# Reordering the steps of a software-pipelined decoder: filler work behind the scores, ACT's exponentials first

**Profiler page.** One profiled execution on the slowest core, in us unless ns is written; L12 is line 12 of the kernel. 1 busy time (PEld: TensorE's weight loads), 2 busy tenths in 40 slices (PEclk: granted clock), 3 DMA queues, 4 the chain that ended last, 5 costly groups with the idle time before them and its releaser, 6 DMA issues.

```text
span 1942.5 us, 51744 instructions
## 1 busy us (share of the span) xinstructions
PE 1821.8 (94%) x15608; PEld 1431.9 (74%) x15608; DVE 1401.1 (72%) x5605; ACT 1335.8 (69%) x4530; POOL 930.6 (48%) x1933
## 2 busy tenths in 40 slices
PE   4999999999999999999999999999999999999986
PEld 3777777777777777777777777777777777777764
DVE  5778777677787667877767887766877677766654
ACT  2667776666777766777666777666777666677752
POOL 2444554444555444555444555444455544444522
PEclk8999999999999999999999999999999999999997
DMA  6000100100010010010010010010010000000000
GB/s 168 34 2 2 47 2 2 35 15 2 14 34 2 2 49 2 2 46 2 2 49 2 2 46 2 2 49 2 2 46 2 2 15 1 2 2 2 1 2 11
DMA packets 52948, 34.18 MB, mean 18 GB/s; under 512 B 21552, under 2 KB 50096, under 8 KB 51888
## 3 DMA queue, kind: packets, MB, share of 16 engines
q1 hardware_dynamic: 52656, 30.64, 6.0%
HBM read 30.11 MB, written 0.52 MB: 16 GB/s over the span
## 4 chain that ended last, share of the span: by engine, by line
PE 64%; DVE 16%; ACT 11%; issue 7%; POOL 1%; DVEq 1%; DMA 0%; SPq 0%; ACTq 0%; POOLq 0%
PE scores L493 18%; PE att L549 14%; ACT probs L744 10%; PE q_ps L518 8%; PE turned L529 7%; DVE scores L865 7%; PE proj L592 4%; PE out_ps L568 4%; DVE min_u L865 3%; DVE v L930 2%; PE proj L621 2%; PE proj L616 2%; PE proj L583 1%; PE proj L596 1%; PE proj L601 1%
## 5 line engine op out<-in xcount | busy, mean ns | idle before, releaser
L1125 POOL TENSOR_SCALAR probs<-probs,row_inv 128x256 f32<-128x256 f32 x1536 | 723.0, 488 | 917.5 <-DVE row_inv L875 917.5
L744 ACT ACTIVATE probs<-scores,min_u 128x256 f32<-128x256 f32 x1536 | 705.3, 475 | 36.7 <-DVE min_u L865 14.8
L764 ACT ACTIVATE q_hi<-q_ps 128x256 fp32r<-128x256 f32 (+1 forms) x384 | 188.4, 491 | 432.2 <-PE q_ps L518 432.2
L865 DVE CUSTOM_DVE_ANT_0 scores<-scores,neg_self 128x256 f32<-128x256 f32 x768 | 303.5, 456 | 229.3 <-PE scores L493 223.9
L865 DVE CUSTOM_DVE_ANT_0 scores<-scores,neg_cross 128x256 f32<-128x256 f32 x768 | 303.1, 457 | 186.2 <-PE scores L493 185.3
L529 PE MATMUL turned<-ident,probs 128*128 128x128 f32 x3072 | 400.8, 274 | 0.0
L529 PEld LDWEIGHTS turned<-ident,probs 128*128 128x128 f32 x3072 | 350.6, 141 | 0.5
L744 ACT ACTIVATION_READ_ACCUMULATOR probs<-scores,min_u 128x1 f32 x1536 | 318.8, 208 | 0.0
L880 DVE COPY probsT<-turned 128x512 f32<-128x512 f32 x384 | 257.2, 670 | 2.2 <-PE turned L529 2.2
L752 ACT ACTIVATE probsT<-turned 128x512 f32<-128x512 f32 x384 | 235.0, 612 | 2.0 <-PE turned L529 1.7
L886 DVE TENSOR_TENSOR q_lo<-q_ps,q_hi 128x256 fp32r<-128x256 f32 (+1 forms) x384 | 211.0, 550 | 10.4 <-ACT q_hi L764 10.4
(11 more groups left out here) (189 smaller groups left out, 3330.1 us busy)
## 6 DMA issues: line engine op xcount, KB each, us to landing
w_qkv<-in_sa_kv SPq DMA_DIRECT2D x6, 1024.0 KB, 6.4
w_qkv<-in_sa_q SPq DMA_DIRECT2D x6, 512.0 KB, 3.8
w_o<-in_sa_ow SPq DMA_DIRECT2D x6, 512.0 KB, 4.0
cw<-in_ca_qT SPq DMA_DIRECT2D x6, 512.0 KB, 6.2
cw<-in_ca_ow SPq DMA_DIRECT2D x6, 512.0 KB, 7.5
cw<-in_ca_kvT SPq DMA_DIRECT2D x24, 128.0 KB, 4.1
w_up<-in_ff_w SPq DMA_DIRECT2D x6, 256.0 KB, 2.8
w_down<-in_ff_w SPq DMA_DIRECT2D x6, 256.0 KB, 3.3
```

The lines of the kernel that those rows point to most:

```text
L744: e = nc.scalar.activation(probs[:, slot, r, :], scores[:, j, r, :], ACT.Exp, bias=min_u[:, slot, r:r + 1], scale=-1.0, accum_out=row_sum[ ...
L764: nc.scalar.activation(q_hi[:, s % 4, 0:n, :], q_ps[:, 0:n, :], ACT.Copy).then_inc(q_hi_taken, 1)
L865: d = nc.vector.tensor_tensor_reduce(out=scores[:, j, r, :], in0=scores[:, j, r, :], in1=neg_cross[:, b, :] if cross else neg_self[:, b, r ...
L1125: g = nc.gpsimd.tensor_scalar(probs[:, slot, r, :], probs[:, slot, r, :], row_inv[:, slot, r:r + 1], 1.0, ALU.mult, ALU.mult)
```

**Starting point.**

- median of 3 runs (lowest to highest): 1942.26 us (1941.11 to 1942.4)
- the profiled execution's own time, its span: 1944.28 us, 1942.5 us
- busy share PE, DVE, ACT, POOL: 94%, 72%, 69%, 48%
- mean granted TensorE clock: 0.983
- chain that ended last: PE 64%, DVE 16%, ACT 11%, issue 7%, POOL 1%
- a cross step without a filler, scores to scores: 808.40 to 812.45 us
- in it, scores to queries on PE: 808.40 to 809.30 us
- a cross step with a filler, turn to filler on PE: 801.47 to 802.34 us

**Computes.**

```python
def step(t, p):
    tn = _ln(t, norm_g, norm_b)
    t = _mha(tn, tn, skv, sq, sow, sob, tgt_mask) + t      # self: q k^T, mask, softmax, v, out projection
    tn = _ln(t, norm_g, norm_b)
    t = _mha(src, tn, ckv, cq, cow, cob, src_mask) + t     # cross, keys and values from the context
    tn = _ln(t, pg, pb)
    t = t + (jax.nn.relu(tn @ w1 + b1) @ w2 + b2)
    return (t, None)
out, _ = jax.lax.scan(step, tgt, stacked)                  # 6 layers
```

**Change tried.** On PE the filler goes from behind the turn to between scores and queries. On ACT the exponentials come first; a norm's eviction stands between the two halves of the exponentials, the other evictions, of the queries too, behind both, and the eviction of att comes at the end of its own step. On DVE a value filler is evicted in its own step, the queries' low part is taken after the second inversion, and the residual of `mlp_down` is added in its own step. POOL's code is as before.

```diff
-            **OUTS, **{s + 1: f for s, f in plan.items() if f[0] in RESIDUAL}}
+            **OUTS, **{s: f for s, f in plan.items() if f[0] in RESIDUAL}}
...
                         pair_scores(seg, s + 1)
+                    if s in seg.plan:
+                        filler(seg, seg.plan[s], weights_of(seg, s, seg.plan[s]))
                     if not (final and s >= STEPS - LEAD):
                         queries(seg, s + LEAD)
...
                         pair_turn(seg, s, 1)
-                    if s in seg.plan:
-                        filler(seg, seg.plan[s], weights_of(seg, s, seg.plan[s]))
...
-            def take(n, f, layer, bank=proj[:, :]):
+            def take(n, f, layer, bank=proj[:, :], turns=0):
 
                 kind, b, c = f
+                wait(act, tn_ready, turns)
                 act.wait_ge(proj_ready, n + 1)
...
-                    if s > seg.steps[0] and not (final and s > STEPS + 1) and not (seg.plan is WARM and s == STEPS + 1):
-                        take_att(seg, s - 2)
                     heads = not (final and s >= STEPS - 1)
+                    f = seg.plan.get(s, ("",))
+                    if heads:
+                        exps(seg, s + 1, 0)
+                    if f[0].startswith("norm"):
+                        take(seg.filler(f), f, seg.layer, turns=seg.turn(f))
+                    if heads:
+                        exps(seg, s + 1, 1)
+                    if f[0] in SPLIT:
+                        take(seg.filler(f), f, seg.layer)
                     if not (final and s >= STEPS - LEAD):
                         take_q(seg, s + LEAD)
-                    if heads:
-                        exps(seg, s + 1, 0)
-                        exps(seg, s + 1, 1)
                     if not (final and s >= STEPS):
                         take_turned(seg, s)
-                    if s in seg.plan and seg.plan[s][0] not in RESIDUAL + ("v",):
-                        take(seg.filler(seg.plan[s]), seg.plan[s], seg.layer)
+                    if f[0] in ("mlp_up", "fold_o", "context"):
+                        take(seg.filler(f), f, seg.layer)
+                    if not (final and s > STEPS) and not (seg.plan is WARM and s == STEPS):
+                        take_att(seg, s - 1)
...
-                    before = seg.plan.get(s - 1, ("",))
-                    if before[0] in SPLIT:
-                        split_fold(seg.fold(before), before)
-                    if before[0] == "v":
-                        take_v(seg.filler(before), before)
+                    filled = seg.plan.get(s, ("",))
+                    if filled[0] == "v":
+                        take_v(seg.filler(filled), filled)
                     f = seg.residual_at.get(s - 1)
...
-                    if not (final and s >= STEPS - LEAD):
-                        take_q(seg, s + LEAD)
                     if heads:
                         invert(seg, s + 1, 0)
                     if turns:
                         take_turned(seg, s)
+                    if filled[0] in SPLIT:
+                        split_fold(seg.fold(filled), filled)
+                    f = seg.residual_at.get(s)
+                    if f:
+                        summed = add(seg, f)
+                    normed = f in seg.normed
+                    if heads:
+                        invert(seg, s + 1, 1)
                     if normed:
                         dve.wait_ge(*summed)
                         moments(f[1])
+                    if not (final and s >= STEPS - LEAD):
+                        take_q(seg, s + LEAD)
```

More of the change, by code:

```diff
@@ L817, in steps @@
                 for s in seg.steps:
-                    if s > seg.steps[0] and not (final and s > STEPS + 1) and not (seg.plan is WARM and s == STEPS + 1):
-                        take_att(seg, s - 2)
                     heads = not (final and s >= STEPS - 1)
+                    f = seg.plan.get(s, ("",))
[7 more added lines that the diff above has]
+                        take(seg.filler(f), f, seg.layer)
                     if not (final and s >= STEPS - LEAD):
                         take_q(seg, s + LEAD)
-                    if heads:
-                        exps(seg, s + 1, 0)
-                        exps(seg, s + 1, 1)
                     if not (final and s >= STEPS):
                         take_turned(seg, s)
-                    if s in seg.plan and seg.plan[s][0] not in RESIDUAL + ("v",):
-                        take(seg.filler(seg.plan[s]), seg.plan[s], seg.layer)
+                    if f[0] in ("mlp_up", "fold_o", "context"):
+                        take(seg.filler(f), f, seg.layer)
+                    if not (final and s > STEPS) and not (seg.plan is WARM and s == STEPS):
+                        take_att(seg, s - 1)
                     for e in behind(s) if final else []:
                         stage(*e)
-                if not final:
-                    take_att(seg, seg.steps[-1] - 1)
             act.wait_ge(half_ready, 1)
@@ L1035, in steps @@
                         shift(seg, s + 1, 1)
-                    before = seg.plan.get(s - 1, ("",))
-                    if before[0] in SPLIT:
-                        split_fold(seg.fold(before), before)
-                    if before[0] == "v":
-                        take_v(seg.filler(before), before)
+                    filled = seg.plan.get(s, ("",))
+                    if filled[0] == "v":
+                        take_v(seg.filler(filled), filled)
                     f = seg.residual_at.get(s - 1)
-                    if s == CUT:
-                        normalise(B - 1, seg.norms_before - 1)
-                    elif f in seg.normed:
+                    if f in seg.normed:
                         normalise(f[1], seg.norm_of(f))
+                    if heads:
+                        invert(seg, s + 1, 0)
+                    if turns:
+                        take_turned(seg, s)
+                    if filled[0] in SPLIT:
+                        split_fold(seg.fold(filled), filled)
                     f = seg.residual_at.get(s)
@@ L1052, in steps @@
                     normed = f in seg.normed
-                    if not (final and s >= STEPS - LEAD):
-                        take_q(seg, s + LEAD)
                     if heads:
-                        invert(seg, s + 1, 0)
-                    if turns:
-                        take_turned(seg, s)
+                        invert(seg, s + 1, 1)
                     if normed:
@@ L1061, in steps @@
                         moments(f[1])
+                    if not (final and s >= STEPS - LEAD):
+                        take_q(seg, s + LEAD)
                     if normed:
                         aggregate(f[1], seg.norm_of(f))
-                    if heads:
-                        invert(seg, s + 1, 1)
-                    if normed:
                         add_eps(f[1], seg.norm_of(f))
@@ L1073, in steps @@
                         stats(WARM_NORMS[s], WARM_NORMS[s])
-                        if s < seg.steps[-1]:
-                            normalise(WARM_NORMS[s], WARM_NORMS[s])
+                        normalise(WARM_NORMS[s], WARM_NORMS[s])
                     if s - SPLIT_UP in range(2):
```

**After the run.** Slower: a run takes 1.7% more time than it did.

The changed kernel takes 1975.24 us (median of 4 runs, 1974.0 to 1975.87) against 1942.33 us: a ratio of 1.017 with a 95% interval of 1.0156 to 1.0183, 33 us slower. The profiled execution took 1974.0 us, its span is 1972.1 us, 29.6 us over the span before.

A forecast was written before the change was run, and what follows sets the result against it. In steps with a filler TensorE's own order was the limit, in cross steps without one the 4.05 us loop of scores, shift and exponentials; 48 us gained, 56 lost: 8 us slower, 1950 us, 8 times in 10 between 1916 and 1980.

The forecast's parts named there:

- The wait of the MLP's first product: Product 0.9 us behind the scores after its norm's step: PE waits about 1.6 us for POOL's split, 24 times, 38 us lost.
- Fillers that no longer wait for the eviction before them: Self steps with a filler: waits for DVE's eviction of the previous filler go, about 0.4 us each, 100 estimated, 40 us gained.
- Steps without a filler: Some seven self steps a layer: exponentials no longer stand behind the queries' eviction, estimated 0.2 us each, 8 us gained.
- The norm's eviction inside the loop: A 0.59 us eviction between exponentials lengthens the 4.05 us loop to 4.65; 36 norms in cross steps, 18 us lost.
- The way to the other side: POOL idle by then or DVE inverting sooner: early split, product waits only 0.4 us, 28 us of loss go, 1922 us.

**Why the prediction came out right in direction and short in size.**

The main cause of the outcome is TensorE's wait for the split of the MLP's norm: the product was moved to 0.9 us behind the scores of the step after its norm, GpSimd splits the norm only after it has scaled both halves of the probabilities, and the 23 steps that hold the first half of the product, in all six layers, grew from 108.0 to 160.9 us. With the split put ahead of the scaling, and nothing else altered, the kernel took 1925.97 instead of 1975.24 us. The forecast was 1950 us, within 1916 to 1980, slower with a chance of 0.55; measured were 33 us more where 8 had been summed. Term by term; a layer's number is the mean of the five layers inside the loop, and six of it stand for the whole:

- **The wait of the MLP's first product, 24 times 1.6 us, 38 us.** The mechanism and its size held: 37.9 us by the steps' lengths once the clock was kept up, and TensorE stood idle for 1.53 to 1.82 us from place to place. It was also right that nothing behind it gives the time back: the steps with the second half stayed at 18.7 us in a layer.
- **The lower clock behind that wait: no term at all.** This is the step that failed. The sum took PE to go on after the wait as before. In 10 of 23 places the granted clock fell after the idle time (0.78 or 0.79 over the step instead of 1.00), and the matmuls behind it started 0.21 instead of 0.12 us apart, some 1.5 us each, 15.0 us in all. With transposes put into the wait, and the wait as long as before, the clock stayed at 1.00 in all 23 and the kernel took 1962.66 us.
- **Fillers that no longer wait for the eviction before them, 40 us gained.** Held: steps with values and folds fell by 5.9 us in a layer, 36 us in six, and the 70 waits for values are gone from the trace. No kernel with this part of the change alone was run.
- **Steps without a filler, 8 us gained in the seven self steps of a layer, because exponentials no longer stand behind the queries' eviction; nothing was put down for the thirteen cross steps.** Wrong in sign: the self steps grew by 0.5 us in a layer, the cross steps by 1.7, together 13 us in six layers. Self steps right behind a value did fall (4.39 to 4.15). But the queries' low part, which DVE took while ACT was at the exponentials, now comes after the last of them, and whatever stands behind it reaches into the next step's shift. In the trace the six cross steps that grew, by 0.1 to 0.3 us, all stand right behind a step in which DVE also splits weights or adds a residual; the other seven are at 4.05 us before and after.

One of the six shows it. DVE after the change:

```profile
840.57 0.42 DVE L891 TENSOR_TENSOR q_lo<-q_ps,q_hi 128x256 fp32r<-128x256 f32 x1
840.91 0.38 DVE L903 CAST qk_hi<-w_qkv 128x256 fp32r<-128x256 f32 x1
841.32 0.57 DVE L905 TENSOR_TENSOR qk_lo<-w_qkv,qk_hi 128x256 fp32r<-128x256 f32 x1
841.82 0.42 DVE L870 CUSTOM_DVE_ANT_0 scores<-scores,neg_cross 128x256 f32<-128x256 f32 x1
```

and before, in the same step of the same layer:

```profile
827.27 0.42 DVE L886 TENSOR_TENSOR q_lo<-q_ps,q_hi 128x256 fp32r<-128x256 f32 x1
...
828.65 0.17 DVE L875 RECIPROCAL row_inv<-row_sum 128x2 f32<-128x2 f32 x1 [0.16 <-ACT probs L744]
828.73 0.45 DVE L898 CAST qk_hi<-w_qkv 128x256 fp32r<-128x256 f32 x1
829.22 0.58 DVE L900 TENSOR_TENSOR qk_lo<-w_qkv,qk_hi 128x256 fp32r<-128x256 f32 x1
829.83 0.43 DVE L865 CUSTOM_DVE_ANT_0 scores<-scores,neg_cross 128x256 f32<-128x256 f32 x1
```

The scores of the next step start at 840.32 and at 828.67: the shift comes 1.50 us behind them instead of 1.16, and the step lasts 4.37 instead of 4.05 us. This is read from the traces; no kernel with the old order of DVE alone was run, so this cause is not shown by a test.

- **The norm's eviction inside the loop, 18 us lost in cross steps.** The mechanism held, the size was too large. Where a step stood at 4.05 us before, it now takes 4.51, one in each layer 4.88 (forecast: 4.65). But two of a layer's six norms in cross steps, and five of all twelve, stand behind a value whose eviction they had waited for, and fell by some 0.35. So the norms in cross steps cost 1.5 us in a layer, 9 us in six, and all norms together 0.9 us, 5 us in six.
- **The way to the other side, a split early enough to leave a wait of 0.4 us and a time of 1922 us,** did not come about: GpSimd reached the split late, as forecast. Made by hand, by putting the split ahead of the scalings, an early split gave 1925.97 us.

With these sizes the sum is 38 + 15 + 13 + 5 - 36 = 35 us; 33 were measured. The sum is rough, for the last layer isn't like the others. Added up from the lengths of the steps, the five layers inside the loop take 35.5 us more, what lies ahead of them 3.5 us less, and what lies behind them, the last layer too, 2.3 us less: 29.7 us, the difference of the two profiled spans. The forecast was right in its direction because the wait it named is most of the loss, and its range was wide enough for the two terms it had wrong, the clock and the steps without a filler, which together make 36 us of difference and were partly made up for by the norms. There is luck in it: the measured time is 5 us inside the range, and the clock fell in 10 of 23 places. Had it fallen in all, by an estimate from the same 1.5 us each, the time would have been about 1995 us, outside.

**What to carry to other kernels.**

When a consumer is moved earlier in an engine's order, follow its input back through the queue of the engine that makes it: here two scalings stood ahead of a 1.2 us split, and swapping those on GpSimd turned a loss of 33 us into a gain of 16. Price a new idle time of TensorE above its length, since the matmuls behind it may run at the lower clock: 38 us of waiting cost 53. And an operation taken out of an engine's slack and put behind the end of the loop's critical chain can cost time even where it was no limit before; here this is read from the traces (0.3 us in such a step) and not tested alone.

**What was not expected of the hardware.**

Idle times of 1.53 to 1.82 us, in a stream that is otherwise busy, were followed by the lower clock in 10 of 23 places; in the other 13 the granted clock is 1.00 and the step is no longer than the wait explains. With the eviction of the other norms put behind both halves of the exponentials (1964.74 us) it was 8 of 23, though the waits were nearly the same (37.9 us in all against 37.6), and not at the same places. In the two traces together the clock fell behind 9 of the 10 waits of 1.82 to 1.83 us, 8 of the 20 of 1.62 to 1.65 us, and 1 of the 16 of 1.53 to 1.56 us. The three lengths stand at different steps, so this doesn't part the length from the place. With 14 transposes put into the wait, 1.75 us of the same time, the granted clock was 1.00 in all 23 places.
